# Scores and value product of a tile by row halves, with other matmuls between the halves

## What was changed

The scores and the value product are each issued as all matmuls of row half 0, then all of row half 1. Between the score halves stands the output projection of tile t-1, between the halves of the value product the V projection of tile t+2. The mask of each half is put in ahead of its own scores. VectorE takes maxima and subtracts by halves, and ScalarE takes exponentials by halves; the counts of the semaphores follow. The sum of the exponentials, their transposes, and the normalisation stay whole.

```diff
--- before.py
+++ after.py
@@ -908,9 +908,9 @@
     c = {}
 
     for name, per in [
-        ("q", 1), ("k", 1), ("v", 1), ("qt", 1), ("kt", 1), ("sc", 1), ("pt", 1), ("o", 1), ("ot", 1), ("wo", 1),
-        ("sq", 2), ("vc", 1), ("qc", 1), ("kc", 1), ("ex", 1), ("ptc", 1), ("oc", 1),
-        ("rq", 3), ("rk", 3), ("ss", 2), ("pr", 2), ("rs", 2), ("on", 1), ("res", 1),
+        ("q", 1), ("k", 1), ("v", 1), ("qt", 1), ("kt", 1), ("sc", 2), ("pt", 1), ("o", 1), ("ot", 1), ("wo", 1),
+        ("sq", 2), ("vc", 1), ("qc", 1), ("kc", 1), ("ex", 2), ("ptc", 1), ("oc", 1),
+        ("rq", 3), ("rk", 3), ("ss", 2), ("pr", 4), ("rs", 2), ("on", 1), ("res", 1),
         ("si", 2), ("rn", 1), ("ad", 2), ("nr", 2),
     ]:
         c[name] = Count(sem(f"t_{name}"), per, 8 * per)
@@ -1125,19 +1125,18 @@
                                     ROT[t % 2][:, 1, 128 * p:128 * p + 128], ident)
             last.then_inc(done("kt"), 1)
 
-        def scores(it, t):
+        def scores(it, t, half):
             j = t % TT
-            tile(pe, "qc", it, t)
-            tile(pe, "kc", it, t)
-            for r in range(2):
-                pe.matmul(bank(S_AT + r), identb, MASKB[:, min(j, 1), :], start=True, stop=True)
+            if half == 0:
+                tile(pe, "qc", it, t)
+                tile(pe, "kc", it, t)
+            pe.matmul(bank(S_AT + half), identb, MASKB[:, min(j, 1), :], start=True, stop=True)
+            rows = slice(64 * half, 64 * half + 64)
             for p in range(PAIRS):
-                for r in range(2):
-                    rows = slice(64 * r, 64 * r + 64)
-                    for w in range(4):
-                        last = pe.matmul(bank(S_AT + r)[32 * w:32 * w + 32, 64 * p:64 * p + 64], QT[rows, p, 32 * w:32 * w + 32],
-                                         KT[rows, p, 128 * j + 32 * w:128 * j + 32 * w + 64], start=False, stop=True,
-                                         skip_group_check=True)
+                for w in range(4):
+                    last = pe.matmul(bank(S_AT + half)[32 * w:32 * w + 32, 64 * p:64 * p + 64], QT[rows, p, 32 * w:32 * w + 32],
+                                     KT[rows, p, 128 * j + 32 * w:128 * j + 32 * w + 64], start=False, stop=True,
+                                     skip_group_check=True)
             last.then_inc(done("sc"), 1)
 
         def turn_probabilities(it, t):
@@ -1149,21 +1148,22 @@
                                     PR[:, p, :, :].rearrange("p r c -> p (r c)"), ident)
             last.then_inc(done("pt"), 1)
 
-        def outputs(it, t):
+        def outputs(it, t, half):
             j = t % TT
-            tile(pe, "ptc", it, t)
-            tile(pe, "res", it, t - 1)
-            pe.wait_ge(s_vb[t % 2], it * (TT // 2 * NVB) + (t // 2 + 2) * NVB)
-            alone(pe)
+            if half == 0:
+                tile(pe, "ptc", it, t)
+                tile(pe, "res", it, t - 1)
+                pe.wait_ge(s_vb[t % 2], it * (TT // 2 * NVB) + (t // 2 + 2) * NVB)
+                alone(pe)
+            rows = slice(64 * half, 64 * half + 64)
             for p in range(PAIRS):
-                for r in range(2):
-                    rows = slice(64 * r, 64 * r + 64)
-                    for w in range(4):
-                        g = 4 * j + w
-                        v = VA[rows, g // 2 + 1, 64 * p:64 * p + 64] if g % 2 else VB[rows, g // 2, 64 * p:64 * p + 64]
-                        last = pe.matmul(bank(O_AT + r)[32 * w:32 * w + 32, 64 * p:64 * p + 64], PT[rows, p, 32 * w:32 * w + 32], v,
-                                         start=True, stop=True)
-            last.then_inc(done("o"), 1)
+                for w in range(4):
+                    g = 4 * j + w
+                    v = VA[rows, g // 2 + 1, 64 * p:64 * p + 64] if g % 2 else VB[rows, g // 2, 64 * p:64 * p + 64]
+                    last = pe.matmul(bank(O_AT + half)[32 * w:32 * w + 32, 64 * p:64 * p + 64], PT[rows, p, 32 * w:32 * w + 32], v,
+                                     start=True, stop=True)
+            if half:
+                last.then_inc(done("o"), 1)
 
         def turn_outputs(it, t):
             tile(pe, "on", it, t)
@@ -1205,16 +1205,18 @@
             last.then_inc(done("w2"), 1)
 
         def slot(it, t, par, ahead, feed=True):
-            scores(it, t)
+            scores(it, t, 0)
             if t != 4 or feed:
                 project_out(it, t - 1, ahead if t == 5 else par)
+            scores(it, t, 1)
             queries(it, t + 2, ahead)
             if feed and t == 5:
                 wait(pe, "xn1", it)
             turn_probabilities(it, t)
             keys(it, t + 2, ahead)
-            outputs(it, t)
+            outputs(it, t, 0)
             vals(it, t + 2, ahead)
+            outputs(it, t, 1)
             if feed and t == 5:
                 widen(it, par, 0)
                 widen(it, par, 1)
@@ -1291,9 +1293,9 @@
             act.activation(KT[:, :, WIN + 128 * j:WIN + 128 * j + 128],
                            two(S_AT).rearrange("p a (h n) -> p (a h) n", n=128), ACT.Copy).then_inc(done("kc"), 1)
 
-        def exps(it, t):
-            tile(act, "pr", it, t)
-            x = PR[:].rearrange("p a r c -> p (a r c)")
+        def exps(it, t, half):
+            tile(act, "pr", it, t, 2 * half + 2)
+            x = PR[:, :, half, :]
             act.activation(x, x, ACT.Exp).then_inc(done("ex"), 1)
 
         def copy_probabilities(it, t):
@@ -1322,7 +1324,8 @@
 
         def slot(it, t, par, feed=True):
             roots(it, t + 1)
-            exps(it, t)
+            exps(it, t, 0)
+            exps(it, t, 1)
             if t == 5 and feed:
                 load_table(2)
             squares(it, t + 2, 0)
@@ -1399,14 +1402,14 @@
             tile(ve, "rn", it, t - 1)
             ve.reciprocal(SI[:], SS[:]).then_inc(done("si"), 1)
 
-        def maxima(it, t):
-            tile(ve, "sc", it, t)
-            ve.tensor_reduce(MX[:].rearrange("p r h -> p (r h)"), two(S_AT).rearrange("p r (h c) -> p (r h) c", c=LD),
-                             AX.X, ALU.max).then_inc(done("pr"), 1)
-            tile(ve, "pr", it, t, 1)
+        def maxima(it, t, half):
+            x = bank(S_AT + half).rearrange("p (h c) -> p h c", c=LD)
+            tile(ve, "sc", it, t, half + 1)
+            ve.tensor_reduce(MX[:, half, :], x, AX.X, ALU.max).then_inc(done("pr"), 1)
+            tile(ve, "pr", it, t, 2 * half + 1)
             tile(ve, "pt", it, t - 1)
-            ve.tensor_tensor(PR[:].rearrange("p a r c -> p r a c"), heads_of(S_AT),
-                             MX[:].unsqueeze(3).broadcast_to([128, 2, PAIRS, LD]), ALU.subtract).then_inc(done("pr"), 1)
+            ve.tensor_tensor(PR[:, :, half, :], x, MX[:, half, :].unsqueeze(2).broadcast_to([128, PAIRS, LD]),
+                             ALU.subtract).then_inc(done("pr"), 1)
 
         def sums(it, t):
             tile(ve, "ex", it, t)
@@ -1469,7 +1472,8 @@
         def slot(it, t, par, ahead, feed=True):
             if t == 5 and feed:
                 scaled(it, par)
-            maxima(it, t)
+            maxima(it, t, 0)
+            maxima(it, t, 1)
             if t != 4 or feed:
                 residual(it, t - 1)
             sums(it, t)
```

## The computation

```python
qkv = x @ Wqkv                       # 128 -> 3 * 1024
q, k = l2norm(q) * qs, l2norm(k) * ksc
q, k = rotary(q), rotary(k)
bq = q.reshape(b, h, nw, 32, 64)
bk2, bv2 = look(bk), look(bv)        # window before and own window: 64 keys
sim = jnp.einsum('bhwie,bhwje->bhwij', bq, bk2) * QK_SCALE
sim = jnp.where(mask, -finfo.max, sim)
attn = softmax(sim, -1)
out = jnp.einsum('bhwij,bhwje->bhwie', attn, bv2)
x = x + out @ Wo                     # then layernorm, gated MLP, residual
```

## The kernel as it stood

| | |
|---|---|
| time, median of 3 runs | 5858.76 us (5856.02 to 5861.7) |
| profiled execution, its own time | 5861.58 us |
| its span | 5859.8 us |
| TensorE matmuls busy | 5081.7 us (87%) |
| TensorE weight loads busy | 3075.2 us (52%) |
| VectorE busy | 4077.2 us (70%) |
| ScalarE busy | 3263.3 us (56%) |
| GpSimd busy | 1906.9 us (33%) |

### One profiled run, no edit

The page is one execution under the profiler, slowest core; times in us unless marked ns, Lnnn a source line. Parts: engine busy times, 40 slices in busy tenths (PEclk is TensorE's granted clock), DMA queues, the critical chain, the costliest instruction groups (busy, mean ns, idle before and its releaser), DMA issues. The chain is left out here.

```text
span 5859.8 us, 181102 instructions
## 1 busy us (share of the span) xinstructions
PE 5081.7 (87%) x73288; PEld 3075.2 (52%) x73288; DVE 4077.2 (70%) x8121; ACT 3263.3 (56%) x4469; POOL 1906.9 (33%) x1113
## 2 busy tenths in 40 slices
PE   6888888888888688899989889999989898999996
PEld 2444443444444365656656556656555565565654
DVE  4556566565655577777777677777777777777776
ACT  3444464454544466666666566666665665666664
POOL 0000000000000144444444444444444444444443
PEclk8889898898998899999999999999999999999998
DMA  2000000000000121112111211121111211121113
GB/s 94 3 7 5 3 5 3 7 5 3 7 1 7 41 62 42 45 42 65 45 39 45 61 42 43 45 61 46 42 42 42 62 42 41 45 63 42 43 42 81
DMA packets 222878, 213.60 MB, mean 36 GB/s; under 512 B 78027, under 2 KB 190942, under 8 KB 220494
## 3 DMA queue, kind: packets, MB, share of 16 engines
q1 hardware_dynamic: 222030, 201.62, 13.6%
HBM read 67.20 MB, written 18.94 MB: 15 GB/s over the span
## 5 line engine op out<-in xcount | busy, mean ns | idle before, releaser
L1540 POOL TENSOR_TENSOR l_ROT<-l_ROT,l_T 128x1024 f32<-128x1024 f32 x392 | 926.9, 2369 | 761.5 <-DVE l_T L1386 751.6
L1546 POOL TENSOR_TENSOR l_ROT<-l_ROT,l_RN 128x1024 f32<-128x1024 f32 x390 | 733.6, 1902 | 889.4 <-ACT l_RN L1313 889.4
L503 ACT ACTIVATE b_PR<-b_SPO,b_NB 128x128 f32<-128x128 f32 (+3 forms) x1024 | 554.8, 560 | 291.4 <-DVE b_NB L625 269.0
L625 DVE CUSTOM_DVE_ANT_0 b_SPO<-banks,b_BIAS 128x128 f32<-128x128 f32 (+3 forms) x1024 | 488.6, 486 | 225.9 <-PE banks L354 139.1
L1280 ACT ACTIVATE l_VA<-banks 128x1024 f32<-128x1024 f32 x196 | 201.0, 1025 | 660.3 <-PE banks L1107 660.3
L1264 ACT ACT_TABLE_LOAD x437 | 560.7, 1283 | 11.0 <-issue 3.3
L1380 DVE TENSOR_TENSOR l_ROT<-banks,l_ROPE 128x1024 f32<-128x1024 f32 x392 | 479.1, 1222 | 98.7 <-ACT l_SQ L1274 88.9
L1274 ACT ACTIVATE l_SQ<-banks 128x1024 f32<-128x1024 f32 x392 | 401.2, 1024 | 181.1 <-PE banks L1097 101.5
L1386 DVE TENSOR_TENSOR l_T<-banks,l_ROPE 128x512 f32<-128x512 f32 x784 | 500.8, 680 | 0.0
L365 PE MATMUL banks<-w_ident,b_PR 128*128 128x128 f32 x2560 | 447.0, 291 | 37.2 <-ACT b_PR L503 37.2
L365 PEld LDWEIGHTS banks<-w_ident,b_PR 128*128 128x128 f32 x2560 | 274.1, 141 | 363.5 <-DVE b_PT L225 113.7
(11 more groups left out here) (195 smaller groups left out, 9774.8 us busy)
## 6 DMA issues: line engine op xcount, KB each, us to landing
l_VB<-l_VA SPq DMA_DIRECT2D x784, 128.0 KB, 2.3
l_XA<-scratch_x_work SPq DMA_DIRECT2D x51, 256.0 KB, 2.8
l_XR<-scratch_x_work SPq DMA_DIRECT2D x49, 256.0 KB, 3.4
scratch_x_work<-l_XO SPq DMA_DIRECT2D x48, 256.0 KB, 3.2
l_WQKV<-in_Wqkv SPq DMA_DIRECT2D x7, 1536.0 KB
l_XL<-l_XRES SPq DMA_DIRECT2D x193, 32.0 KB
l_XL<-l_XRES SPq DMA_DIRECT2D x193, 31.8 KB
b_PT<-scratch_ebrow SPq DMA_DIRECT2D x4, 1024.0 KB, 9.5
```

The source lines that it names most:

```text
L503: act.activation(PR[u % NS][:, 0:n], SP_[u % NS][:, 0:n], ACT.Exp, bias=NBI[u % NS][:], scale=-1.0)\
L625: ve.tensor_tensor_reduce(out=SP_[u % NS][:, 0:n], in0=SC[u % NS][:, 0:n], in1=bias, scale=-1.0, scalar=3e38, op0=ALU.add, op1=ALU.min, ac ...
L1540: pool.tensor_tensor(x, x, T2[:, i, :], ALU.add).then_inc(done("ad"), 1)
L1546: pool.tensor_tensor(x, x, RN[:, LH * i:LH * i + LH].unsqueeze(2).broadcast_to([128, LH, LD]), ALU.mult).then_inc(done("nr"), 1)
```

## Measured

New time over old: 1.0047, so close to no change.

The changed kernel takes 5888.08 us (5879.81 to 5889.19) against 5858.76 us, both medians of 5 runs: ratio 1.0047, 95% interval 1.0032 to 1.0061. It is slower, by 29 us. The forecast was 6060 us in a range of 5930 to 6180, so the direction was right and the size seven times too large.

The account below looks back on a forecast made before the run. The prediction took TensorE to bound the local layers, with VectorE and ScalarE having little slack. Lost overlap in scores and value product plus new waits made about 1.1 us a slot, about 200 us over 194 slots: 6060 us, range 5930 to 6180.

Parts of the forecast that it names:

- the first: In local layers TensorE sets the pace: in a slot of about 15 us it has hardly a gap between groups.
- The sum: Extra time per local-layer slot: 0.4 + 0.4 + 0.3 + 0.0 to 0.2, about 1.1 us; about 200 us over 194 slots.
- Two row halves side by side: Scores and value product: one half has only four places, so separated halves cost 0.3 to 0.5 us more each.
- The waits of the softmax: About 0.3 us before the transposes for the second half's exponential; the V projection waits about 0.2 us for VectorE's query products.
- The prediction's strongest contrary case: Small matmuls limited by issue (12 ns each): halves cost nothing, earlier softmax helps, about 5770 us; chance of faster 0.08.
- Its price of 90 us for the wait for the exponentials: In the contrary case, an earlier softmax start removes most of TensorE's wait for the exponentials, put at 90 us.

## Afterwards

### Why the prediction had the direction and not the size

**The main cause.** The change made TensorE's work longer and its idle time shorter, by nearly the same amount. Take the stretch from 2100 to 5700 us, in the local layers, by slot (one tile's turn). The kernel before had 3253.8 / 185 = 17.59 us of matmul time and 346.2 / 185 = 1.87 us of idle time. The changed kernel shows 3343.7 / 184 = 18.17 us and 256.3 / 184 = 1.39 us, but its trace lacks the 388 mask matmuls (72900 matmuls to 73288 weight loads). In a run with the scores split and the value product whole, whose trace has them, the wait for ScalarE ahead of the masks was 34.7 us; if it is the same here, about 67 of the 108 us before the score matmuls are mask work. With that estimate the changed kernel has 18.53 us of work and 1.03 us of idle time: +0.94 - 0.84 = +0.10 us a slot, or about 20 us over 194 slots. From first to last matmul the local layers took 3800 us and then 3823, and the medians differ by 29 us.

**The step that failed** was the first: that in a slot TensorE goes "from group to group with hardly a gap". It was read from one slot that had no pause. In the stretch above the kernel before had 128 pauses of over 1 us, 240 us in all. In 109 of them (215 us) nothing but "issue" held TensorE, mostly in or right behind the bursts of small matmuls, and the granted clock was 0.97. These were there to be seen before the change. The sum took nothing off for them, and it kept the matmuls' durations although 218 us had been run at half clock. With the bursts broken in two the "issue" pauses fell from 215 to 6 us and the low clock from 218 to 27 us. Half of the 191 us difference, about 96 us, is what the clock gave back, and it is already inside the +0.94 us: at an unchanged clock the work would have risen by about 1.5 us a slot. No run changed the clock by itself, so this share is worked out, not isolated.

**Two row halves side by side.** The prediction said that 64 small matmuls overlap about five deep only because the row halves alternate, and that separated halves cost 0.3 to 0.5 us more for the scores and the same for the value product. The mechanism was right. With the row halves one after the other and nothing else changed, the kernel was 1.73% slower, and the two groups took 0.44 and 0.40 us more a slot. But the change also puts other matmuls between the halves, and there the two groups took 0.65 and 0.63 us more (403.9 and 401.7 us in 184 slots, against 284.9 and 288.2 in 185): 1.28 us where the sum had 0.8. The masks, one ahead of each half, took another 0.17 us a slot in the run with the scores split alone; the sum had nothing for them. The Trainium skill, "TensorE: Matmul & The Clock Gate", Part 3, "The mechanism", says that matmuls in different row and column groups of the array run side by side; the trace agrees.

**The waits of the softmax.** The prediction had 0.3 us a slot before the transposes of the probabilities. They now wait in every slot, 57.7 us in the stretch or 0.31 us a slot, as forecast; but the kernel before already waited in 25 slots, up to 1.6 us (29.6 us), so that the net is 0.15 us. The V projection was to wait up to 0.2 us; it waits 0.12 (22.6 us in 184 slots).

**How much was luck.** The costs were larger than the forecast 1.1 us a slot, about 1.7 with the four numbers above, and what came back, pauses of 1.1 and clock of about 0.5 us, was not in the sum at all. The two nearly cancel. So the direction hung on a small difference of two large amounts, and that it came out as forecast was in good part luck.

**What ended the pauses.** Not the softmax by halves: alone it left 220 of 240 us (kernel 0.48% faster). Not slower issue alone: row halves back to back left 160 us. What did was to put a group of large matmuls into the middle of the 64 small ones: with the V projection between two groups of four head pairs, and row halves still alternating, the pauses at the value product vanished and the kernel before became 1.84% faster (0.9816, interval 0.9796 to 0.9836). The "issue" pauses are, by all that the traces show, TensorE waiting for its own instructions: 96% of the distances between them are multiples of 256 instructions, to within 6, and in the median they end 1.4 us after a 16 KB block of instructions has landed. With only the scores split, the pauses at the untouched value product were halved too (29 instead of 55). Why is not shown; a lead of the code that carries over from one group to the next would fit, but how large it is was not measured.

**The other way the time might have ended.** The prediction's strongest contrary case, matmuls limited by issue so that halves cost nothing, was wrong on the cost. It came near the point in one thing: the supply of instructions did limit this kernel, in pauses, not in the pace within a burst. Its price of 90 us for the wait for the exponentials was too high as well: that is idle time of the weight loads, and the matmuls themselves sat idle for 29.6 us there.

### What to carry to other kernels

When TensorE's list of waits names "issue" at groups of many tiny matmuls, and the granted clock is below 1 with no other wait to explain it, count instructions: hundreds in a microsecond or two can outrun their own supply, and each pause may cost a stretch at half clock on top. Break the burst with large matmuls, and split it so that row groups still alternate; here, cutting along the row groups lost in overlap what the calmer supply gained. And read a slot's slack from totals over many slots, since one clean slot hides what happens in every other one.

### What the runs showed of the hardware that was not expected

- Pauses of about 2 us in TensorE while no engine or DMA of the program held it: 98 at the two groups of small matmuls in 185 slots. In the median "issue" pause a 16 KB block of instructions had landed 1.4 us before the end.
- The clock fell at pauses of this length: behind the one of 1.95 us at 2859 us it stood at 0.50 from 2862.2 to 2865.5 us, and the V projection took 2.94 instead of 1.94 us. 60 of the 109 "issue" pauses had this effect, and none of the 19 waits for the exponentials, of 1.1 to 1.6 us.
- 64 fp32 matmuls of 64 rows, 32 columns and 64 moving columns: 1.54 us with row halves alternating, 1.98 us one half after the other, 2.2 us with the halves apart (403.9 us in 184 slots), 1.72 us in two groups of four head pairs apart (327.7 us in 191 slots).
